# Graph attention on one core: where TensorE sums the third group of a block of edges

## What was changed

In the first round TensorE sums group 2 of a block at the end of its work for that block, after it has turned group 0. The sum of the preceding block's group 2 behind the maximum is left out. The turning of group 2 stays in the next block, as do its copy by ScalarE and its add by VectorE. The tail block has one group; it is summed within its own step now.

```diff
             def attend(last, blk, nxt):
 
                 def sum_scaled(q):
-                    if blk and q < len(blk.sizes) - 1:
+                    if blk and q < len(blk.sizes):
                         pe.wait_ge(scaled, blk.group + q + 1)
                         sum_group(0, blk, q)
...
                     pe.matmul(max_col, minus_ones[0:1, :], run_max[s][0:1, 0:1], start=True, stop=True).then_inc(max_wide, 1)
-                if last:
-                    q = len(last.sizes) - 1
-                    pe.wait_ge(scaled, last.group + q + 1)
-                    sum_group(0, last, q)
                 ahead = len(nxt.sizes) if nxt else 0
...
                 sum_scaled(1)
                 for q in range(len(blk.sizes) - 2 if blk else 0):
                     turn_group(0, blk, q)
+                sum_scaled(2)
```

## The computation

```python
h = jnp.einsum('ni,hio->hno', x, W)
edge_attn = leaky_relu(attn_src[:, src] + attn_dst[:, dst], negative_slope=0.2)
edge_attn_exp = jnp.exp(edge_attn - jnp.max(edge_attn))
attn_sum = segment_sum(edge_attn_exp.T, dst, num_segments=N)
attn_norm = edge_attn_exp / (attn_sum[dst].T + 1e-10)
out = segment_sum((attn_norm[..., None] * h[:, src]).transpose(1, 0, 2), dst, num_segments=N)
...
# second layer, twice: h = x @ W; agg = segment_sum(w[:, None] * h[src], dst) + b
```

## Baseline

| quantity | value |
|---|---|
| median of three runs | 6348.65 us |
| profiled execution: time, span | 6349.58 us, 6347.7 us |
| TensorE matmul, busy | 4780.8 us (75%) |
| VectorE, busy | 2983.7 us (47%) |
| ScalarE, busy | 1530.0 us (24%) |
| GpSimd, busy | 4533.0 us (71%), of it 4454.2 us gathers |
| granted TensorE clock, mean | 0.828 |

### Profiler output for the unedited kernel

How to read it: one execution, slowest core, us unless ns; L and a number is a source line. 1 busy time by engine, 2 the same in 40 slices (tenths; PEclk the granted TensorE clock), 3 DMA queues, 4 the chain that set the end, 5 groups by cost and what they waited for, 6 DMA issues and landing times. The chain is left out here.

```text
span 6347.7 us, 103885 instructions
## 1 busy us (share of the span) xinstructions
PE 4780.8 (75%) x19579; PEld 2479.4 (39%) x19579; DVE 2983.7 (47%) x8410; ACT 1530.0 (24%) x5109; POOL 4533.0 (71%) x4756
## 2 busy tenths in 40 slices
PE   6577777777777777887878888886777777777776
PEld 5333333333333353444444444443333333333333
DVE  6566666666666664333333333334444444444443
ACT  3222222222222241111111111111222222222222
POOL 1477777777777747777777777776777777777775
PEclk9788888888888858888888888887888888888888
DMA  8444444444444464444444444443444444444443
GB/s 215 114 131 133 132 132 131 132 133 130 131 133 133 133 191 122 123 126 124 125 125 123 125 123 125 125 124 104 131 131 131 132 129 132 130 132 130 132 131 107
DMA packets 495258, 832.58 MB, mean 131 GB/s; under 512 B 170774, under 2 KB 334947, under 8 KB 495203
## 3 DMA queue, kind: packets, MB, share of 16 engines
q0 software_dynamic: 226480, 627.90, 34.8%
q1 hardware_dynamic: 224304, 165.11, 9.4%
q10 hardware_dynamic: 44418, 38.94, 2.0%
HBM read 773.37 MB, written 58.13 MB: 131 GB/s over the span
## 5 line engine op out<-in xcount | busy, mean ns | idle before, releaser
L692 POOL DMA_INDIRECT work<-table,idx x4689 | 4454.2, 950 | 1598.3 <-issue 1275.3
L1061 PE MATMUL wide<-work,hots 128*64 128x256 f32 (+1 forms) x9378 | 2931.7, 467 | 780.5 <-DMA work<-table,idx 558.7
L1061 PEld LDWEIGHTS wide<-work,hots 128*64 128x64 f32 x9378 | 1432.3, 164 | 2007.1 <-issue 1464.5
L1687 DVE TENSOR_TENSOR sums<-sums,wide 128x128 f32 x782 | 225.5, 288 | 2044.8 <-PE wide L1077 1903.1
L795 ACT ACTIVATE group_sums<-wide 64x256 f32<-64x256 f32 (+1 forms) x1173 | 444.6, 379 | 1930.7 <-PE wide L1066 1920.2
L1066 PE MATMUL wide<-heads 64*64 64x256 f32 (+1 forms) x2346 | 877.5, 459 | 0.0
L1674 DVE TENSOR_SCALAR hots<-wide,rel_cols,heads 128x64 f32<-128x64 f32 x3126 | 811.4, 334 | 95.2 <-DVE sums L1687 91.4
L1077 PE MATMUL wide<-ident,group_sums 64*128 64x64 f32 x2346 | 383.5, 244 | 129.8 <-ACT group_sums L795 107.3
L1066 PEld LDWEIGHTS wide<-heads 64*64 64x64 f32 x2346 | 248.0, 148 | 578.8 <-issue 578.8
L1503 DVE TENSOR_TENSOR work<-work,wide 128x1024 f32<-128x1024 f32 x391 | 465.4, 1218 | 9.7 <-ACT wide L821 1.6
L1077 PEld LDWEIGHTS wide<-ident,group_sums 64*128 64x128 f32 x2346 | 231.8, 137 | 428.1 <-issue 412.7
(11 more groups left out here) (204 smaller groups left out, 2934.8 us busy)
## 6 DMA issues: line engine op xcount, KB each, us to landing
heads<-table SPq DMA_DIRECT2D x1173, 64.0 KB
work<-table,idx POOLq DMA_INDIRECT x4689
heads<-rel_flat SPq DMA_DIRECT2D x130, 192.0 KB, 3.3
table<-work SPq DMA_DIRECT2D x48, 264.0 KB, 2.3
table<-heads ACTq DMA_DIRECT2D x129, 96.0 KB
heads<-table SPq DMA_DIRECT2D x129, 96.0 KB
out<-heads ACTq DMA_DIRECT2D x129, 96.0 KB
work<-in_x SPq DMA_DIRECT2D x48, 256.0 KB, 3.0
```

Source lines behind the costliest of these rows:

```text
L692: pool.indirect_dma_start(gathered(blk.slot, widths[r])[0:blk.rows, c, 0:row_widths[r]], None, tables[r], bass.IndirectOffsetOnAxis(ap=idx ...
L1061: mm = pe.matmul(banks[2 + half][0:WINDOW, 0:widths[r]], hot[blk.slot][0:rows, c * WINDOW:(c + 1) * WINDOW], gathered(blk.slot, widths[r]) ...
L1687: dve.tensor_tensor(win, win, new, ALU.add).then_inc(R[r]["added"], 1)
```

## Expected

GpSimd issuing gathers was taken to bound the first round, with a small wait for the third sum. Removing that wait gave 6348.65 - 34 = 6314 us, range 6296 to 6336, with little counted for shorter gathers.

## Timing with the edit

New time over old: 1.0065, so slower.

The changed kernel takes 6391.8 us (median of four runs, 6386.54 to 6401.02), against 6349.85 us before: a ratio of 1.0065, 95% interval 1.0052 to 1.0077. The profiled execution has a span of 6393.9 us.

A forecast was written before the change was run, and what follows sets the result against it.

The forecast's parts named there:

- What bounds the kernel before: First round: GpSimd issuing gathers sets the time, 15.41 us a block, of which 15.17 us is for twelve gathers.
- The gain of 34 us from GpSimd's wait: First round: the third sum moves ahead of the next maximum, so GpSimd's extra wait goes, 0.265 us x 130 blocks.
- TensorE's own loop just fits: First round after the change: three sums in series, 3.9, 2.6 and 2.6 us, end 15.6 us after the top transpose.
- The way to the slower side: First round: clock stays low through second and third sums, 1.3 us each; 117 us slower, about 6465 us; slower 0.11.
- Shorter gathers as a second term, 10 ns each: First-round gathers, 956 ns in the mean against 946 later, lose their stretch: 16 us more, little of it counted.

## Afterwards

### Why the prediction was wrong

- **What bounds the kernel before: right.** GpSimd's gathers, at about 15 us a block, with a small wait for the third sum, were said to set the time. With TensorE made quick enough in two different ways, a block took about that: 15.08 us with eight matmuls added to its wait for the scaled rows (kernel 6316 us), and 15.12 us with the fifth matmuls of the second and third sums left out (6314 us).
- **The gain of 34 us from GpSimd's wait: there to be had, and not had.** The prediction took 0.265 us a block off and got 6314 us. About that is what the changed order gives once TensorE's loop fits: 6316.12 us with eight matmuls added to its wait, 40 us below the 6356.3 us of the kernel before timed beside it (ratio 0.9936, 0.9920 to 0.9953). That the two numbers lie so close is in part luck: in the traced execution of that kernel (6300.13 us) a block was 0.36 us shorter than before, not 0.265. In the changed kernel itself another loop had become longer than GpSimd's.
- **"TensorE's own loop just fits", about 15.6 us from one top transpose to the next, of which 1.4 us can be spared because VectorE reads the transpose that late: the step that failed.** The spare time was there. VectorE reads the transpose 0.3 us after its start in the changed kernel, 1.55 us before, and the first sum starts 4.0 us behind it and not 5.1; 15.6 less 1.4 is 14.2 us, and the short blocks take 13.9. But two of the terms were too small. The first sum was put at 3.9 us, from one block of the trace; over 97 blocks before the change the sum in that position took 4.53 us in the mean and 4.77 us in the median, and after it the first sum takes 4.52 and 4.86 us. The second sum was put at 2.6 us; it takes 3.63 us in the mean, over 4 us in the 59 long blocks. The two make the loop 1.65 us longer, about 15.8 us, where GpSimd's gathers need 15.1. The long block from 995.3 us on is 4.0 us from the top transpose to the first sum, then 4.9, 0.9, 4.2, 0.3 and 2.5 us for first sum, picks, second sum, turn and third sum: 16.8 us.
- **The way to the slower side: the right mechanism, the wrong chance and size.** It was the clock staying low through the second and third sums, 16.3 us a block and 6465 us in all, at a chance of 0.11. (By its own terms that block is 15.6 + 2.6 - 1.4 = 16.8 us, not 16.3.) The clock did stay low, through the second sum but never the third, in 59 of 94 blocks: 35 blocks of about 13.9 us and 59 of 16.9 us give 15.79 us, and 6391.8 us.
- **Shorter gathers as a second term, 10 ns each: not seen.** A gather of the changed kernel's first round still takes 956 ns in the mean; with the eight matmuls added it took 952 ns.

**The main cause.** Before the change the third sum ran inside TensorE's wait for the next block's scaled rows. It ran there largely at the lower clock (4.53 us in the mean, none of 97 under 3.9 us, where a sum at the high clock takes 2.6), begun before the next block's first rows were scaled (1010.03 us against 1012.55 us in one block), and it brought the clock up for the two sums behind it (2.77 and 2.57 us). The change leaves that wait empty, 2.83 us a block. The lower clock now falls on the first sum (4.52 us) and in 59 of 95 blocks on the second, and both stand in series in TensorE's loop from one maximum to the next. That loop, 13.9 us where the clock rises early and 16.9 us where it does not, is 15.79 us in the mean, above GpSimd's 15.08 us and the old order's 15.44 us.

That it is the clock and not the series alone is shown by one run: with eight matmuls of the identity in the emptied wait, order and sums unchanged, the granted clock from 600 to 2100 us rose from 0.76 to 0.91, no second sum was long, and the kernel took 6316 us. That TensorE's loop is what sets the time is shown by another: the same eight matmuls put between the picks and the second sum made it 6572 us. In the rows the granted clock has two levels here, 0.50 (1.2 GHz) and 1.00 (2.4 GHz), and in the changed kernel each of 95 first sums behind the empty wait began at 0.50 and took at least 3.9 us. The Trainium skill, in "TensorE: Matmul & The Clock Gate", section "What's actually happening", says that "the default state is throttled, and activity releases the throttle"; by that rule, filling the wait should bring the sums to the high clock, and the trace agrees: 82 of 100 first sums and all second sums were short. The eight matmuls themselves took 2.9 us in the mean, against 2.0 at the high clock, so that part of the low clock now falls on them and not on the sums.

Open is what decides between a short block and a long one, that is, whether the clock rises within the first sum or within the second. Open is also how the old order's remaining 0.36 us a block over 15.08 us divides: six matmuls added to the old order ahead of its wait for the maximum shortened its third sum to 2.89 us and moved the time by 0.09% only (6341.94 us). With the third sum placed between the next block's top transpose and the spread of its maximum the kernel takes 6344.63 us, as before the change within the measurement; its second sums were short in all 98 blocks, so this run does not tell the place from the clock either.

### What to carry to other kernels

Work that an engine does while it waits for another is free as long as it fits into the wait, and here the third sum also bore the low clock that otherwise fell on the sums behind it. Before moving such work out, add up the engine's own loop without it, with the sums behind the new gap at the low clock as well as at the high one, and with durations from the mean of many blocks rather than from one. A small wait on the bounding engine (here 0.27 us a block) is worth removing only if no second loop lies within that distance. The two block times, 13.9 and 16.9 us, were what pointed to the clock here; the mean alone hides them.

### What the runs showed of the hardware

- In the changed kernel, after the top transpose, a turn and the one-row matmul in 1.2 us and then a wait of 2.83 us, the first sum began at the lower clock in each of 95 blocks. With the third sum placed behind the top transpose the gap was 2.06 us, behind that sum and the one-row matmul; the first sum behind it took 4.26 us in the mean and never under 4.0. There the clock was low at the start of the first sum in 41 of 97 blocks and fell within the sum in the others, when TensorE was at work again.
- Matmuls with a purpose only for the clock can shorten a kernel: eight of 128 columns, 2.9 us of TensorE time a block in the mean, gave 76 us against the changed kernel (6391.8 to 6316.12 us) and 0.64% against the one before.
